# A sparse-aware graph layer on one core: lists of neighbours spread on chip, all transposes on TensorE, GpSimd's subtractions paced

## The chip, the cores and the metric

One core of a Trainium2 chip runs the whole kernel. The metric is the device time of one execution in microseconds; 2.7 us are 2% of it. Times inside the kernel are counted from the first instruction of one profiled execution.

## The reference

For x (2048 x 512) and an adjacency matrix adj (2048 x 2048) whose entries off the diagonal are nearly all zero, the reference computes, with 4-bit activations and 3-bit weights:

```python
h  = maximum(layernorm(x), 0)
hq = round(minimum(h / act_alpha, 1) * 15)
wq = round(abs(clip((W - mean(W)) / std(W) / wgt_alpha, -1, 1)) * 7) * sign(...)
support = relu(hq @ wq * scale)
sup = round(minimum(support / act_alpha2, 1) * 15)
x1 = x + adj @ sup * out_scale
out = x1 + attention(maximum(layernorm(x1), 0), adj)
```

The attention is masked by adj: a pair is masked unless adj truncates to at least one, and the diagonal's score is fixed. Where no entry of adj reaches one, each row attends to itself alone, and the last line is x1 plus its own normalised and rectified row. The kernel screens adj for such entries while it works, and a general branch behind the fast path computes the attention if one is met.

## The kernel before, in words

T = 16 blocks of P = 128 rows. The work has two stages.

**First stage.** For each block j, ScalarE rounds the normalised block to 16-bit integers (`round_h`, L552), it is transposed, VectorE bounds it into `h_qT` (`bound_hT`, L1044), TensorE multiplies with the weights (`support`, L1351), ScalarE applies the relu (`relu_sup`, L562), and VectorE writes the support twice, as a half in `sup_h` and as fp32 in `sup` (`quantise_sup`, L1057; the two semaphores are `sup_h_ready` and `sup_ready`). TensorE then adds block j's part to the first four output tiles, in banks 0 to 3 (`aggregate_first`, L1368): four matmuls with the adjacency's half-precision first part `hi` and four with the fp32 second part `lo`. Blocks 0 to 5 (TURN) are transposed on TensorE; blocks 6 to 15 by transposing DMAs on SyncE's queue (L457 to L465), between which that queue also loads tile 4.

A chunk of adj is 128 x 2048; the first stage's chunks are cut in four pieces of 512, numbered p. ScalarE copies piece p into `hi` (`split_piece`, L519), and then `lo = raw - hi` is formed, for pieces 1 to 9 by VectorE (L1062) and for pieces 0 and 10 to 19 by GpSimd (L751). Pieces 0 to 15 belong to the first four tiles, pieces 16 to 19 to tile 4. GpSimd starts a piece as soon as `hi` is there.

**Second stage.** Tiles 4 to 15 follow on TensorE in order. Eight are dense (`aggregate`, L1423): 16 matmuls with `hi`, 16 with `lo`. Their `lo` comes from VectorE's `split_lo` (L1113). Tiles 9, 11, 13 and 15 are sparse (`aggregate_picked`, L1399): of their 2048 neighbours only up to 48 in each of 8 spans (the lists, 32 in all) are fetched. During the first stage VectorE flags the columns that hold anything (`flag_half`, L1069, on halves of these tiles that ScalarE's queue loads, `load_half`). `list_values` turns flags into node numbers, TensorE transposes them inside tile 4 (`list_members`, L1385), and VectorE searches each list for its 48 largest numbers in six rounds (`find`, L1091). So the lists lie on 32 partitions, one each. A gather needs them down the 128 partitions, 12 columns of indices in `at_sb`: `find_places` (L1097) adds each list's offset, and SyncE writes the result to memory and reads it back in the other order (`turn_lists`, L429). GpSimd then gathers rows of adj and of the supports (`gather_rows`, L818; `gather_sup`, L829).

VectorE's, ScalarE's and GpSimd's orders of work are written out by hand (L1150 to L1337, L606 to L689, L759 to L870); each engine takes its instructions strictly in that order and waits on semaphores. On TensorE, turn j of the loop at L1469 issues support(j-1), half of aggregate_first(j-2), the transposes of block j where TensorE has them, and the other half.

## Time and profile before

| | |
|---|---|
| median of 3 runs | 136.79 us (136.31 to 140.98) |
| the profiled execution | 137.0 us, of which the span of the instructions is 135.1 |
| busy share of the span | TensorE 86%, VectorE 84%, ScalarE 71%, GpSimd 51% |
| granted TensorE clock, mean | 0.989 |

The span runs from the first to the last instruction; the 1.9 us around it are not in the trace. In rows, PE is TensorE's matmuls and transposes, PEld its weight loads, DVE VectorE, ACT ScalarE, POOL GpSimd, SP SyncE; a `q` behind an engine is its DMA queue. L12 is line 12 of the kernel before.

### The profile page before, as it was taken

What the parts mean: (1) busy time and instruction counts of PE and PEld (TensorE: products, weight loads), DVE (VectorE), ACT (ScalarE), POOL (GpSimd) and SP (SyncE); (2) the same over time, 40 slices, a digit from 0 to 9 for tenths busy, and PEclk for the clock granted to TensorE, in tenths of its full rate; (3) what the DMA queues carried; (4) which work ended last, traced back from release to release, by engine and by line L of the source; (5) the groups of instructions that cost most, each with busy time, mean ns of one, the idle gap of its engine ahead of it and who ended that gap; (6) DMA issues with size and microseconds to landing.
All of it is one profiled execution on the core that took longest, in us unless ns stands there. A gap on an engine that the chain in (4) does not pass through costs nothing.

```text
span 135.1 us, 1932 instructions
## 1 busy us (share of the span) xinstructions
PE 116.0 (86%) x558; PEld 70.2 (52%) x558; DVE 114.1 (84%) x249; ACT 96.2 (71%) x145; POOL 69.4 (51%) x104
## 2 busy tenths in 40 slices
PE   0199999969998599979999999999999999999700
PEld 0196445535544265534565757484855657648500
DVE  0689899939977996996899999999949999999990
ACT  3667967677749979754999997998807899936200
POOL 2464533143850853993000067997897897890120
PEclk9999999999999999999999999999999999999995
DMA  4999999997599999999697199813825333426422
GB/s 138 326 426 400 401 417 388 304 230 195 125 302 274 217 306 278 320 386 414 229 310 315 10 325 409 323 50 126 301 62 181 114 108 125 136 78 233 158 76 93
DMA packets 18288, 32.45 MB, mean 240 GB/s; under 512 B 7841, under 2 KB 10658, under 8 KB 16738
## 3 DMA queue, kind: packets, MB, share of 16 engines
q1 hardware_dynamic: 15730, 24.29, 53.1%
q10 hardware_dynamic: 1584, 5.64, 13.2%
q0 software_dynamic: 960, 2.36, 6.3%
q8 instruction: 6, 0.10, 0.3%
q14 instruction: 8, 0.07, 0.2%
HBM read 24.66 MB, written 6.30 MB: 229 GB/s over the span
## 4 chain that ended last, share of the span: by engine, by line
DVE 28%; issue 21%; POOL 18%; DMA 11%; PE 8%; ACT 4%; DVEq 0%; ACTq 0%; POOLq 0%
POOL narrow L836 6%; DMA raw<-adj_t 6%; DVE st L1015 6%; POOL raw L824 4%; POOL rs L743 4%; PE acc L1361 4%; DVE ring L1122 4%; DVE x_sb L1260 4%; DMA h_iT<-h_i 3%; DVE sup_h L1059 2%; DVE most L1072 2%; DVE lo L1115 2%; ACT z_sup L567 2%; PE acc L1374 2%; PE acc L1379 2%
## 5 line engine op out<-in xcount | busy, mean ns | idle before, releaser
L1441 PE MATMUL acc<-sup,lo 128*128 128x512 f32 x128 | 32.0, 402 | 0.0
L1435 PE MATMUL acc<-sup_h,hi 128*128 128x512 f16 x128 | 29.0, 380 | 0.0
L1441 PEld LDWEIGHTS acc<-sup,lo 128*128 128x128 f32 x128 | 24.0, 188 | 5.7
L540 ACT ACTIVATE junk<-raw,below 128x2048 uint8<-128x2048 f32 x12 | 23.9, 1994 | 0.4
L824 POOL DMA_INDIRECT raw<-adj_g,at_sb x12 | 11.9, 993 | 19.6 <-DMA at_sb<-at_d 16.5
L1379 PE MATMUL acc<-sup,lo 128*128 128x512 f32 x64 | 21.6, 448 | 0.3 <-DVE sup L1060 0.3
L1435 PEld LDWEIGHTS acc<-sup_h,hi 128*128 128x128 f16 x128 | 11.9, 98 | 15.4 <-issue 2.2
L1015 DVE BATCH_NORM_STATS2 st<-x_sb 128x6 f32<-128x512 f32 x29 | 19.4, 685 | 0.4
L1361 PE MATMUL acc<-w_q,h_qT 128*128 128x512 bf16 x64 | 16.5, 383 | 3.2 <-DVE h_qT L1055 3.1
L836 POOL DMA_INDIRECT narrow<-sup_d,at_sb x12 | 16.8, 1403 | 3.7 <-issue 3.7
L1374 PE MATMUL acc<-sup_h,hi 128*128 128x512 f16 x64 | 17.1, 380 | 1.5 <-DVE sup_h L1059 1.5
L743 POOL TENSOR_TENSOR rs<-ve,minus_half 128x2 f32<-128x2 f32 (+2 forms) x16 | 14.3, 895 | 6.4 <-DVE ve L1025 6.1
L1115 DVE TENSOR_TENSOR lo<-raw,hi 128x2048 fp32r<-128x2048 f32 x7 | 16.0, 2283 | 1.8 <-ACT hi L532 1.8
L532 ACT ACTIVATE hi<-raw 128x2048 f16<-128x2048 f32 x7 | 13.3, 1906 | 5.4 <-PE acc L1379 3.4
L567 ACT ACTIVATE z_sup<-acc,cn 128x512 int16<-128x512 f32 x16 | 10.9, 681 | 7.5 <-PE acc L1361 7.5
L755 POOL TENSOR_TENSOR lo<-raw,hi 128x512 fp32r<-128x512 f32 x11 | 12.9, 1187 | 6.0 <-ACT hi L525 6.0
L1379 PEld LDWEIGHTS acc<-sup,lo 128*128 128x128 f32 x64 | 11.9, 189 | 4.5 <-DVE sup L1060 0.9
L559 ACT ACTIVATE h_i<-x_sb,nb,rs 128x512 int16<-128x512 f32 x14 | 11.1, 807 | 2.7 <-POOL nb L786 2.6
L589 ACT ACTIVATE ring<-x_sb,mv 128x512 f32<-128x512 f32 x15 | 10.0, 710 | 3.7 <-DVE ve L1025 2.7
L525 ACT ACTIVATE hi<-raw 128x512 f16<-128x512 f32 x20 | 12.3, 617 | 0.0
L1122 DVE SCALAR_TENSOR_TENSOR ring<-ring,rs,x_sb 128x512 f32<-128x512 f32 x15 | 10.6, 750 | 2.0 <-POOL rs L743 2.0
L583 ACT ACTIVATE wide<-narrow 128x1536 fp32r<-128x1536 f16 x4 | 5.9, 1487 | 7.6 <-DMA narrow<-sup_d,at_sb 7.6
(117 smaller groups left out, 154.6 us busy)
## 6 DMA issues: line engine op xcount, KB each, us to landing
raw<-adj_t SPq DMA_DIRECT2D x11, 1024.0 KB, 5.5
raw<-adj_t ACTq DMA_DIRECT2D x8, 512.0 KB, 4.9
out<-ring SPq DMA_DIRECT2D x15, 256.0 KB
x_sb<-x SPq DMA_DIRECT2D x3, 1024.0 KB, 14.0
sup_d<-sup_h SPq DMA_DIRECT2D x4, 512.0 KB
w_sb<-weight SPq DMA_DIRECT2D x4, 258.0 KB, 4.2
raw<-adj_t ACTq DMA_DIRECT2D x1, 1024.0 KB, 5.5
x_sb<-x SPq DMA_DIRECT2D x1, 512.0 KB, 5.8
```

Source lines behind the costliest of these rows:

```text
L540: nc.scalar.activation(junk[:, :], raw[:, k % RAW, :], ACT.Relu, bias=below[:, :], accum_out=screen[:, k:k + 1]).then_inc(screened, 1)
L743: nc.gpsimd.tensor_tensor(rs[:, a:a + m], ve[:, a:a + m], minus_half[:, 0:m], ALU.pow).then_inc(r_ready, 1)
L824: nc.gpsimd.indirect_dma_start(picked(n)[:, j * P:(j + 1) * P], None, adj_g, bass.IndirectOffsetOnAxis(ap=at_sb[:, 0, n * BLOCKS + j:n * B ...
L836: nc.gpsimd.indirect_dma_start(narrow[:, n, j * D:(j + 1) * D], None, sup_d, bass.IndirectOffsetOnAxis(ap=at_sb[:, 1, n * BLOCKS + j:n * B ...
L1015: return nc.vector.bn_stats(st[:, t, :], x_sb[:, t, :])
L1115: nc.vector.tensor_tensor(lo[:, k % PARTS, :], raw[:, k % RAW, :], hi[:, k % PARTS, :], ALU.subtract).then_inc(lo_ready, 1)
L1122: nc.vector.scalar_tensor_tensor(ring[:, t % RING, :], ring[:, t % RING, :], rs[:, t:t + 1], x_sb[:, t, :], ALU.mult, ALU.subtract).then_i ...
L1361: ins = nc.tensor.matmul(ps_S[j % 2][:, :], h_qT[:, j % 2, k * P:(k + 1) * P], w_q[:, k, :], start=(k == 0), stop=(k == KD - 1))
L1374: nc.tensor.matmul(acc[t][:, :], part(hi, k % PARTS, at), sup_h[:, j, :], start=(j == 0), stop=False)
L1379: ins = nc.tensor.matmul(acc[t][:, :], part(lo, k % PARTS, at), sup[:, j, :], start=False, stop=(j == T - 1))
L1435: nc.tensor.matmul(bank[:, cols], part(hi, k % PARTS, j), sup_h[:, j, cols], start=(j == 0), stop=False)
L1441: ins = nc.tensor.matmul(bank[:, cols], part(lo, k % PARTS, j), sup[:, j, cols], start=False, stop=(j == T - 1))
```

## The change

The lists: VectorE's last round writes the found numbers to a bf16 copy; TensorE multiplies it with a 0/1 matrix (`spread`), four matmuls of 32 rows by 48 columns into bank 7, inside tile 5; VectorE masks each partition's own turn out of 16, reduces, and adds offsets into `at_sb`. Nothing goes through memory. GpSimd builds the constants behind groups 10 and 12 of its first-stage loop.

The subtractions: GpSimd's piece p waits for `sup_ready` of block p (pieces 16 to 19: of all 16), and GpSimd also takes tile 5's `lo`, in four pieces, instead of VectorE. VectorE's subtractions become a scalar_tensor_tensor (times 1.0, minus) instead of a tensor_tensor.

The transposes: all blocks on TensorE. Tile 4's load moves from SyncE to ScalarE's queue, rounding blocks 12 to 15 comes one turn later, and ScalarE's split of tile 6 stands one screen earlier.

```diff
@@ SyncE
-            def turn_lists():
-                sp.wait_ge(found_ready, 2)
-                sp.dma_start(at_d.rearrange("y (q s) -> q y s", s=PICKED), found_at[0:S * LISTS, :, :]).then_inc(at_out, 16)
-                sp.wait_ge(at_out, 16)
-                for y in range(2):
-                    sp.dma_start(at_sb[:, y, :]..., at_d[y]...).then_inc(at_in, 16)
-            for j in range(TURN, T):
-                wait_h(sp, j)
-                if j >= TURN + SLOTS:
-                    wait_hT(sp, j - SLOTS)
-                sp.dma_start_transpose(h_iT[:, j % SLOTS, :, :], h_i[:, j % SLOTS, :]).then_inc(h_turned[j % SLOTS], 16)
-                if j == 11:
-                    load_adj(GT)
             load_adj(GT + 1)
...
-            turn_lists()
@@ ScalarE
-                for t in (j + 1, j + 2, j + 3):
-                    if t < T and t == j + (1 if t < AHEAD else 2 if t < FURTHER else 3):
+                for t in (j + 1, j + 2):
+                    if t < T and (t < AHEAD and t == j + 1 or t >= AHEAD and t == j + 2):
                         round_h(t)
...
-                if j == 8:
-                    act.dma_start(raw[:, 3, :], adj_t[3]).then_inc(adj_in[3], 16)
+                if j in (8, 12):
+                    k = 3 if j == 8 else GT
+                    act.dma_start(raw[:, k, :], adj_t[k]).then_inc(adj_in[k], 16)
...
             screen_ones(3)
+            split_hi(6)
             screen_ones(4)
-            split_hi(6)
@@ GpSimd, in the loop over first_ln
                 if a == 10:
...
+                    pool.wait_ge(wq_ready, KD)
+                    nc.gpsimd.memset(steps[:, 0, :], float(SPAN + 1)).then_inc(steps_zero, 1)
+                    nc.gpsimd.memset(steps[:, 1, :], float(SPAN)).then_inc(steps_zero, 1)
+                    nc.gpsimd.iota(list_base[:, 2:2 + S], ...).then_inc(steps_ready, 1)
+                    nc.gpsimd.memset(spread[0:S * LISTS, :, :], 0.0).then_inc(spread_zero, 1)
+                    pool.wait_ge(steps_zero, 2)
+                    nc.gpsimd.affine_select(out=steps[:, :, :], ...).then_inc(steps_ready, 1)
+                if a == 12:
+                    pool.wait_ge(spread_zero, 1)
...
+                    nc.gpsimd.affine_select(out=by_list, ...).then_inc(spread_ready, 1)
...
-            for p in POOL_LO[1:]:
+            for p in [p for p in POOL_LO if p >= 10]:
+                pool.wait_ge(sup_ready, min(p + 1, T))
                 lo_of_piece(p)
+            for q in range(4):
+                wait_hi(pool, GT + 1)
+                cols = slice(q * PIECE, (q + 1) * PIECE)
+                nc.gpsimd.tensor_tensor(lo[:, (GT + 1) % PARTS, cols], raw[:, (GT + 1) % RAW, cols],
+                                        hi[:, (GT + 1) % PARTS, cols], ALU.subtract).then_inc(lo_five, 1)
@@ VectorE
             def bound_hT(j):
-                if j < TURN:
-                    dve.wait_ge(hqT_in_psum, j + 1)
-                    turned = psT_i[j % 2]
-                else:
-                    dve.wait_ge(h_turned[j % SLOTS], 16 * ((j - TURN) // SLOTS + 1))
-                    turned = h_iT[:, j % SLOTS, :, :].rearrange("p k i -> p (k i)")
+                dve.wait_ge(hqT_in_psum, j + 1)
...
+            def list_offsets():
+                nc.vector.tensor_reduce(turn[:, :], ident.rearrange("p (l u) -> p u l", u=DEEP), AX_X,
+                                        ALU.add).then_inc(offsets_ready, 1)
+                dve.wait_ge(steps_ready, 2)
+                chain(nc.vector.tensor_reduce(list_base[:, 0:2], steps[:, :, :], AX_X, ALU.add))
+                nc.vector.tensor_scalar(list_base[:, 2:2 + S], list_base[:, 2:2 + S], list_base[:, 0:1], None,
+                                        ALU.add).then_inc(offsets_ready, 1)
+            def place_lists():
+                dve.wait_ge(offsets_ready, 2)
+                dve.wait_ge(lists_spread, 1)
+                chain(nc.vector.tensor_tensor(of_turn[:, :, :], acc[7][:, 0:S * PICKED]..., turn..., ALU.mult))
+                chain(nc.vector.tensor_reduce(placed[:, :], of_turn[:, :, :], AX_X, ALU.add))
+                nc.vector.tensor_tensor(at_sb[:, 0, :]..., placed..., list_base..., ALU.add).then_inc(at_ready, 1)
+                nc.vector.tensor_scalar(at_sb[:, 1, :], placed[:, :], list_base[:, 1:2], None, ALU.add).then_inc(at_ready, 1)
...
             lo_of_piece(8)
             flag_half(0)
+            list_offsets()
...
             list_values()
-            split_lo(5)
             take_members()
             for r in range(PICKED // 8):
                 find(r)
-            find_places()
+            place_lists()
@@ TensorE
+            def spread_lists():
+                pe.wait_ge(found_ready, 1)
+                pe.wait_ge(spread_ready, 1)
+                pe.wait_ge(z_ready, T)
+                rows = slice(0, S * LISTS)
+                for n in range(S):
+                    ins = nc.tensor.matmul(acc[7][:, n * PICKED:(n + 1) * PICKED], spread[rows, n, :], found_16[rows, :],
+                                           start=True, stop=True)
+                ins.then_inc(lists_spread, 1)
@@ aggregate(t)
+                if t == 7:
+                    pe.wait_ge(at_ready, 2)
...
-                    if t == GT:
-                        list_members()
-                    wait_lo(pe, k)
+                        if t == GT and j == 6:
+                            list_members()
+                        if t == GT + 1 and j == 12:
+                            spread_lists()
+                    if k > GT + 1:
+                        wait_lo(pe, k)
                     for j in range(T):
+                        if k == GT and j % 4 == 0:
+                            wait_lo_piece(pe, 4 * GT + j // 4)
+                        if k == GT + 1 and j % 4 == 0:
+                            pe.wait_ge(lo_five, j // 4 + 1)
...
-                if j < TURN:
+                if j < T:
                     aggregate_first(j - 2, range(GT // 2))
                     transposes(j)
                     aggregate_first(j - 2, range(GT // 2, GT))
```

## Rows read from the trace of the kernel before

**Rows 1.** The page's slices: TensorE's busy tenths in 40 equal parts.

```profile
PE   0199999969998599979999999999999999999700
```

**Rows 2.** Timeline of TensorE, first parts of tiles 4, 5, 6: start us, us, instruction.

```profile
62.44 3.63 PE L1435 MATMUL acc<-sup_h,hi 128*128 128x512 f16 x16
...
69.99 3.63 PE L1435 MATMUL acc<-sup_h,hi 128*128 128x512 f16 x16
...
77.11 3.63 PE L1435 MATMUL acc<-sup_h,hi 128*128 128x512 f16 x16
```

**Rows 3.** Waits, longest first: engine, line, waited for: us, times, longest.

```profile
POOL raw L824 <- DMA at_sb<-at_d: 16.5, 1, 16.5
```

**Rows 4.** Timeline of TensorE, supports 5, 7, 8, 11 and 15; idle time before in brackets.

```profile
25.68 1.04 PE L1361 MATMUL acc<-w_q,h_qT 128*128 128x512 bf16 x4
...
32.33 1.04 PE L1361 MATMUL acc<-w_q,h_qT 128*128 128x512 bf16 x4
...
34.99 1.04 PE L1361 MATMUL acc<-w_q,h_qT 128*128 128x512 bf16 x4
...
45.20 1.04 PE L1361 MATMUL acc<-w_q,h_qT 128*128 128x512 bf16 x4 [1.19 <-DVE h_qT L1055]
...
56.30 1.04 PE L1361 MATMUL acc<-w_q,h_qT 128*128 128x512 bf16 x4
```

**Rows 5.** Timeline at the first stage's end: VectorE's last copy, TensorE's last matmuls.

```profile
59.12 0.93 DVE L1059 TENSOR_SCALAR sup_h<-z_sup 128x512 f16<-128x512 int16 x1
...
61.40 1.20 PE L1379 MATMUL acc<-sup,lo 128*128 128x512 f32 x4 [0.25 <-DVE sup L1060]
```

**Rows 6.** Timeline of VectorE, bounding blocks 6, 10, 11 and copying support 9.

```profile
29.32 0.29 DVE L1055 TENSOR_SCALAR h_qT<-h_iT 128x512 bf16<-128x512 int16 x1 [2.37 <-DMA h_iT<-h_i]
...
40.84 0.29 DVE L1055 TENSOR_SCALAR h_qT<-h_iT 128x512 bf16<-128x512 int16 x1 [1.00 <-DMA h_iT<-h_i]
...
41.44 0.29 DVE L1059 TENSOR_SCALAR sup_h<-z_sup 128x512 f16<-128x512 int16 x1 [0.31 <-ACT z_sup L567]
...
44.85 0.28 DVE L1055 TENSOR_SCALAR h_qT<-h_iT 128x512 bf16<-128x512 int16 x1
```

**Rows 7.** Timeline of turn 4, which has its transposes on TensorE.

```profile
24.54 0.40 PE L1347 MATMUL acc<-ident,h_i 128*128 128x128 bf16 x4
...
24.77 0.59 PE L1374 MATMUL acc<-sup_h,hi 128*128 128x512 f16 x2
...
24.98 0.42 DVE L1055 TENSOR_SCALAR h_qT<-acc 128x512 bf16<-128x512 int16 x1
...
25.32 0.28 DVE L1059 TENSOR_SCALAR sup_h<-z_sup 128x512 f16<-128x512 int16 x1
25.52 0.42 DVE L1060 TENSOR_SCALAR sup<-z_sup 128x512 fp32r<-128x512 int16 x1
```

**Rows 8.** Groups by line, shapes apart: busy us, mean ns, idle before, releaser.

```profile
L755 POOL TENSOR_TENSOR lo<-raw,hi 128x512 fp32r<-128x512 f32 x11 | 12.9, 1187 | 6.0 <-ACT hi L525 6.0
...
L567 ACT ACTIVATE z_sup<-acc,cn 128x512 int16<-128x512 f32 x16 | 10.9, 681 | 7.5 <-PE acc L1361 7.5
...
L1122 DVE SCALAR_TENSOR_TENSOR ring<-ring,rs,x_sb 128x512 f32<-128x512 f32 x15 | 10.6, 750 | 2.0 <-POOL rs L743 2.0
...
L1066 DVE TENSOR_TENSOR lo<-raw,hi 128x512 fp32r<-128x512 f32 x9 | 6.2, 684 | 0.0
...
L1055 DVE TENSOR_SCALAR h_qT<-h_iT 128x512 bf16<-128x512 int16 x10 | 2.8, 284 | 3.4 <-DMA h_iT<-h_i 3.4
...
L1055 DVE TENSOR_SCALAR h_qT<-acc 128x512 bf16<-128x512 int16 x5 | 2.1, 421 | 0.1
```

**Rows 9.** Timeline of VectorE, the list search's first and last instruction but two.

```profile
66.94 0.41 DVE L1088 CAST members<-acc 32x256 f32<-32x256 bf16 x1
...
73.13 0.23 DVE L1101 TENSOR_SCALAR found_at<-found,base 32x48 int32<-32x48 f32 x1
```

**Rows 10.** The halves' loads on ScalarE's queue (L370): us from issue to landing.

```profile
DMA to landing us min/median/max: 4.0/4.9/8.6
```

More of the change, by code:

```diff
@@ L39, with gnn_kernel @@
 PICKED = 48
-def gnn_kernel(nc, x, adj, adj_t, adj_u, adj_g, weight, pairs, wq_t, bq, wk_t, bk, is_pair, sup_d, at_d, out):
+def gnn_kernel(nc, x, adj, adj_t, adj_u, adj_g, weight, pairs, wq_t, bq, wk_t, bk, is_pair, sup_d, out):
     N, D = x.shape
@@ L55, in gnn_kernel @@
     EARLY = 2
-    TURN = 6
-    AHEAD, FURTHER = 8, 12
+    AHEAD = 8
     SLOTS = 4
@@ L142, in gnn_kernel @@
         nb = sb("nb", [P, T], F32)
-        h_iT = over("h_iT", [P, SLOTS, KD, P], I16, w_at + 4 * (D + 8))
         junk = over("junk", [P, CHUNK], U8, w_i_at)
@@ L153, in gnn_kernel @@
         found = over("found", [P, PICKED], F32, w_at + 4 * SPAN)
-        found_at = over("found_at", [P, 2, PICKED], I32, w_at + 4 * SPAN + 4 * PICKED)
+        found_16 = over("found_16", [P, PICKED], BF16, w_at + 4 * SPAN + 4 * PICKED)
+        spread_at = w_at + 4 * (D + 8)
+        spread = over("spread", [P, S, P], BF16, spread_at)
+        of_turn = over("of_turn", [P, S * BLOCKS, DEEP], F32, spread_at + 2 * S * P)
+        small_at = spread_at + 2 * S * P + 4 * S * PICKED
+        turn = over("turn", [P, DEEP], F32, small_at)
+        placed = over("placed", [P, S * BLOCKS], F32, small_at + 64)
+        list_base = over("list_base", [P, 2 + S], F32, small_at + 128)
+        steps = over("steps", [P, 2, LISTS - 1], F32, small_at + 160)
         row = 4 * N
@@ L238, in gnn_kernel @@
         hqT_in_psum = sem("hqT_in_psum")
-        h_turned = [sem(f"h_turned{b}") for b in range(SLOTS)]
         hqT_ready = sem("hqT_ready")
@@ new lines, in _ @@
+                if a == 12:
+                    pool.wait_ge(spread_zero, 1)
+                    by_list = spread[0:S * LISTS, :, :].rearrange("q n (l u) -> q n l u", u=DEEP)
+                    nc.gpsimd.affine_select(out=by_list, in_=by_list, compare_op=ALU.not_equal, fill=1.0, base=0,
+                                            pattern=[[-LISTS, S], [-1, LISTS], [0, DEEP]], channel_multiplier=1).then_inc(spread_ready, 1)
+                    nc.gpsimd.tensor_tensor(cc(C_OUT0), cc(C_RSC), scs(S_SCALE), ALU.mult).then_inc(const_part, 1)
+                    pool.wait_ge(const_part, 3)
+                    nc.gpsimd.tensor_scalar(cc(C_OUT), cc(C_OUT0), 1.0 / ACT_LEVELS, scs(S_AA2), ALU.mult,
+                                            ALU.mult).then_inc(const_out, 1)
+                    nc.gpsimd.tensor_scalar(cc(C_NEG), cc(C_OUT0), -1.0 / ACT_LEVELS, scs(S_AA2), ALU.mult,
+                                            ALU.mult).then_inc(const_out, 1)
+                    for p in [p for p in POOL_LO if GT < p < 10]:
+                        pool.wait_ge(sup_ready, p + 1)
+                        lo_of_piece(p)
@@ L1094, in find @@
                 chain(nc.vector.max(found[rows, cols], members[rows, :]))
+                if r == PICKED // 8 - 1:
+                    nc.vector.tensor_copy(found_16[rows, :], found[rows, :]).then_inc(found_ready, 1)
                 chain(nc.vector.match_replace(members[rows, :], found[rows, cols], members[rows, :], 0.0))
[L1097 to L1105 removed]
+                if r == PICKED // 8 - 1:
+                    nc.vector.tensor_reduce(beyond[rows, 1:2], members[rows, :], AX_X, ALU.max).then_inc(beyond_ready, 1)
```

86 lines of the change are left out of this document (35 added, 51 removed).

## The prediction

> **What bounds the kernel now.** I read the page's slices first: TensorE stands at 9 tenths or more from slice 18 almost to the end [rows 1]. The timeline of TensorE then shows how full that stretch is. Tile 4 begins at 62.44 us, tile 5 at 69.99, tile 6 at 77.11 [rows 2]: a dense late tile takes 7.12 us, tile 4 takes 7.55 because the two list transposes sit in it (0.43 more), and nothing is idle between them. So from 62.44 us on TensorE is the bound, and only what makes its first matmul of tile 4 start earlier, or what is added to or taken from TensorE after it, moves the end.
>
> The waits point elsewhere: their longest entry is GpSimd's first gather, 16.5 us for the lists to come back through memory [rows 3]. That is the wait that the change's first part removes, and I count it as nothing: the gathers feed tile 9, TensorE goes through tiles 4 to 8 without a gap meanwhile, and [rows 2] shows no stretch to pull in.
>
> What is left is the first stage. I call turn j the time from support(j) to support(j+1) on TensorE. Without transposes a turn with no stall takes 34.99 - 32.33 = 2.66 us (12 matmuls: 4 of support, 8 of the aggregate, 0.89 per four) [rows 4]. From support(5) at 25.68 to tile 4 at 62.44 are 36.76 us. Ten turns of 2.66, one support with aggregate 14 (2.66), four first-part matmuls (0.89) and the last four with the gap behind them (62.44 - 61.40 = 1.04 [rows 2, 5]) make 31.2. So 5.6 us of the first stage are stalls, and two places show where they arise [rows 4, 6]: support(11) waits 1.19 us for VectorE's bounded block, which itself waited for the transposing DMA (1.00 us for block 10). At the end VectorE's half copy of support 15 takes 0.93 us where 0.28 is usual [rows 5, 7], while GpSimd subtracts, and TensorE waits.
>
> **The change part by part.**
>
> *Ten transposes on TensorE.* Turns 5 to 14 gain four transposes each. In the turns that have them now, the aggregate's next matmul starts 0.23 us behind the first transpose (24.77 - 24.54) [rows 7], so a turn becomes 2.89 us. If TensorE were never held up, tile 4 would begin at 25.68 + 10 x 2.89 + 4.59 = 59.2, which is 3.2 us earlier. That is the most the first stage can give back, and two things stand against it.
>
> The row shows four transposes in 0.40 us and the next matmul 0.23 behind their start [rows 7]. The Trainium skill (TensorE: Matmul & The Clock Gate, Part 4: PE-mode transpose) has a transpose of this size at about 275 ns in a kernel's context. Were they not overlapped, that would be, as an estimate from that page, 1.1 us a turn and some 9 us over ten turns. The row decides against it; it stays below as a rival with a small chance and a price from rows.
>
> *VectorE up to support 11.* It is nearly full there. Block 6 is bounded at 29.32 and block 11 at 44.85, with waits of 1.00 and 0.31 between: 14.22 us of work [rows 6]. The change adds 137 ns for each of five blocks read from PSUM (421 instead of 284 ns [rows 8]), 0.69 in all. The new subtraction form is not shown at this size; its nearest row is the other three-operand instruction, 750 against 684 ns [rows 8], 0.07 for each of pieces 5 to 9, 0.33 in all (bounds 0 and 0.66). The list offsets are three small instructions; the nearest row is 0.23 [rows 9], so 0.65 with their waits (bounds 0.45 and 1.2). That is 15.9 us. It can begin earlier than now: transposes of block 6 follow support(5) and half an aggregate, 25.68 + 0.89 + 0.89 = 27.46, and the bounding starts 0.44 behind them (24.98 - 24.54 [rows 7]), at 27.90. VectorE also has to wait for the transposes of blocks 7 and 8, which I put at 0.6 together. Block 11 is then bounded at 44.4, and support(11) starts 0.35 later (45.20 - 44.85 [rows 4, 6]), at 44.75, against 45.20: 0.45 us gained of the 3.2.
>
> *The turns with GpSimd's pieces.* From piece 10 on GpSimd's subtraction waits for sup(j). VectorE bounds block j+1 before it copies support j, and bounding now waits for transposes that TensorE issues behind the second-part matmuls of block j-1. So there is a ring: transposes to bounding 0.44, to the half copy 0.34, to the full copy 0.20, its 0.42 [rows 7], about 0.08 to GpSimd, a piece 1.19 [rows 8], 0.06 to TensorE, two matmuls 0.45, and the next transposes: 3.18 us a turn where TensorE alone needs 2.89. The piece is the term to doubt: below, it is hidden wholly and the ring falls under 2.89; above, each piece waits for one more VectorE copy of 0.42 and the ring is 3.6. I take its row, since all eleven pieces average 1.19 beside a busy VectorE. Going on from block 11 at 44.4: sup(10) is done at 45.4, piece 10 at 46.6, transposes of block 12 at 47.1, of block 15 three rings later at 56.7, support(15) at 57.8 (now 56.30). Behind it there is no aggregate left to hide the piece: support ends 58.7, relu 0.68 [rows 8], two copies 0.62, piece 15 done at 61.4, and the last four matmuls with their gap 1.04: tile 4 at 62.5. Now it is 62.44. What pacing gives VectorE (0.28 instead of 0.93 for the copy, and the like for the full copy) is paid back by the piece that now starts only behind it. This term is +0.1 us, with bounds -3.2 and, five pieces 0.42 later, +2.1.
>
> *Behind tile 4.* Four small matmuls spread the lists inside tile 5. The nearest row is the pair of list transposes, 7.55 - 7.12 = 0.43 us [rows 2]; I take 0.43 (bounds 0.2 and 1.0). Eight waits more stand between second-part matmuls of tiles 4 and 5; already met, they cost almost nothing (the three such waits of a clean turn fit into its 2.66 [rows 4]); I take 0.1, bounds 0 and 1. Are they met? GpSimd goes from piece 15 at 61.4 through four pieces of tile 4 to 66.2, where tile 4's second parts begin about 62.5 + 0.43 + 3.5 (16 matmuls of 0.22) = 66.4 and need only the first of them; tile 5's four end at 71 and are needed at 74.0. Should that cover of 3 us go, tile 5 is late by the rest.
>
> The list search takes 73.13 - 66.94 = 6.2 us on VectorE [rows 9]. With the list transposes moved to the seventh matmul of tile 4 it runs from about 64.4 to 70.6, and the spread matmuls stand at the thirteenth of tile 5, at 72.9: met, 2.3 us to spare. VectorE then stands idle until they are done (73.3), with tile 6's second parts and the residuals queued behind; four small instructions (0.23 each with their waits, 1.2 us) and four times 0.684 for tile 6 [rows 8, 9] end at 77.2, needed at 81.1.
>
> *Costed at nothing.* GpSimd's constants for the lists, hidden by its own idle time before the pieces; rounding blocks 12 to 15 a turn later on ScalarE, hidden by the two turns until their transposes (a delay beyond 5 us would go to TensorE one to one); tile 4's load on ScalarE's queue and tile 5's load earlier on SyncE's, both freed by the transposes that leave the queues; ScalarE's new order of tile 6 and a screen, hidden by a tile's 7.12 us.
>
> *The sum*, against the profiled execution's own 137.0 us (span 135.1): +0.1 + 0.43 + 0.1 = +0.6, 137.6. That execution stands 0.2 above the median of 136.79, so I forecast 137.4 us. About 2% (2.7 us) is what a measurement of this kernel can tell from no change, so this is none.
>
> **The rivals.**
>
> *TensorE runs free.* The pieces come out of the ring, because VectorE is handed its supports early enough; turns take 2.89 us and tile 4 begins at 59.2 to 60. For it: the ring exceeds TensorE's turn by only 0.29. Against: the last piece has nothing to hide behind. Time: 136.8 - 3.2 + 0.5 = 134.1 to 135.
>
> *The lists come late to TensorE.* In tile 4 the list transposes stand nine matmuls earlier than now, and in tile 5 TensorE waits for the search. The halves' loads land within 4.0 to 8.6 us [rows 10]; by the ring's times the relu ahead of the last one ends at 53.0, so it lands by 61.6 and its flags are there about 63, where tile 4 asks for them at 64.0. Behind that each microsecond stops TensorE for one: a landing 3.7 us behind the slowest of now costs 2.7, and the time is 140.1 us. For it: SyncE and ScalarE now load tiles 4 and 5 together with the last halves. Against: the transposing DMAs are gone.
>
> *Transposes held apart.* The two list transposes cost tile 4 0.43 us [rows 2]; four at that price are 0.86 a turn instead of 0.23, and ten turns 6.3 more than the free ones: tile 4 at 65.5, 137.0 - 0.2 + 3.1 + 0.5 = 140.4. Against it: the 0.23 is the same instruction in the same place. This is how the figure of the Trainium skill's page above (TensorE: Matmul & The Clock Gate, Part 4: PE-mode transpose) would come to bear.
>
> *Pacing does not do what it says.* A piece still meets the next turn's copies; each meeting costs 0.65 on the half copy [rows 5, 7] and, I estimate, as much on the full one; two or three of them inside the ring are 3 us: 140.4.
>
> **How the numbers follow.** The forecast 0.66, all of it within 2%. TensorE free 0.22: 0.12 faster by over 2%, 0.10 within. Lists late 0.08, pacing 0.03 and transposes 0.01 count as slower. Faster 0.12, same 0.76, slower 0.12. The range reaches to the free case, 134.2, and up to 139.6, where the ring's upper end (+2.1) and most of the late lists lie.
>
> **What would show it.** Right: supports 12 to 15 some 3.2 us apart, TensorE waiting for GpSimd's subtraction there; bounding at about 420 ns; the half copies all near 0.28; tile 4 at 62 to 63, tile 5 as long as tile 4 (7.5), the gathers starting some 4 us earlier and nobody gaining by it. Wrong: tile 4 before 61, turns under 3.0, or a TensorE gap behind tile 4.

## The result and the profile after

The kernel after takes 137.97 us (median of ten runs, 137.59 to 139.78) against 136.99 for the kernel before (ten runs, 135.44 to 141.22). The ratio is 1.0124, 95% interval 1.0086 to 1.0161: slightly slower, and no change by the 2% bound. Ratios, here and below, leave out the executions that are more than 1.5% above the fastest of their kernel, and medians keep them, so the quotient of the two medians is smaller. The profiled execution of the kernel after took 139.37 us (span 137.6). It began late: support 5 starts at 26.97 us where [rows 4] has 25.68. In the profiles of this study it starts anywhere from 25.2 to 27.7 us, with the same work ahead of it in nearly all of them, so times are counted from support 5 below.

TensorE's timeline after, answering to [rows 2, 4, 5] (start, us, instruction, idle time before it):

```profile
26.97 1.04 PE L1374 MATMUL acc<-w_q,h_qT 128*128 128x512 bf16 x4
...
36.06 1.04 PE L1374 MATMUL acc<-w_q,h_qT 128*128 128x512 bf16 x4
38.97 1.04 PE L1374 MATMUL acc<-w_q,h_qT 128*128 128x512 bf16 x4
42.56 1.04 PE L1374 MATMUL acc<-w_q,h_qT 128*128 128x512 bf16 x4 [0.54 <-DVE h_qT L1051]
46.30 1.04 PE L1374 MATMUL acc<-w_q,h_qT 128*128 128x512 bf16 x4 [0.68 <-DVE h_qT L1051]
49.84 1.04 PE L1374 MATMUL acc<-w_q,h_qT 128*128 128x512 bf16 x4
53.16 1.04 PE L1374 MATMUL acc<-w_q,h_qT 128*128 128x512 bf16 x4
56.48 1.04 PE L1374 MATMUL acc<-w_q,h_qT 128*128 128x512 bf16 x4
59.82 1.04 PE L1374 MATMUL acc<-w_q,h_qT 128*128 128x512 bf16 x4
...
64.64 1.69 PE L1461 MATMUL acc<-sup_h,hi 128*128 128x512 f16 x7
...
72.09 2.98 PE L1461 MATMUL acc<-sup_h,hi 128*128 128x512 f16 x13
75.00 0.27 PE L1413 MATMUL acc<-found,spread 32*128 32x48 bf16 x4
...
79.50 3.63 PE L1461 MATMUL acc<-sup_h,hi 128*128 128x512 f16 x16
```

The reader is to see three things. Up to support 9 a turn with its transposes takes 2.9 to 3.1 us (38.97 - 36.06 is the shorter kind). Supports 10 and 11 wait for VectorE's bounding. From support 11 on the turns are 3.3 to 3.5 us, with no idle time in front of the supports: the wait sits elsewhere in the turn. From support 5 to tile 4 are 37.67 us, before 36.76. Tile 4 then takes 7.45 us (before 7.55), tile 5 with the spread matmuls 7.41 (before 7.12), and the rest is as long as before: 58.1 us from tile 6 to the end, 58.0 before. The sum is 0.91 - 0.10 + 0.29 + 0.1 = 1.2 us, on 137.0 us of the profiled execution before: 138.2, beside the median of 137.97. The ratio stands for more, some 1.7 us (0.0124 of 136.2, the median of the six executions of before that it keeps); the other 0.5 us isn't placed by the two profiles.

Where the turns got long shows in the timeline of all engines over one of them, between the second-part matmuls of block 13 and of block 14 ([rows 7] has such a turn without GpSimd in it):

```profile
58.14 0.70 PE L1392 MATMUL acc<-sup,lo 128*128 128x512 f32 x2 [0.18 <-POOL lo L743]
...
58.68 0.40 PE L1360 MATMUL acc<-ident,h_i 128*128 128x128 bf16 x4
...
59.12 0.42 DVE L1051 TENSOR_SCALAR h_qT<-acc 128x512 bf16<-128x512 int16 x1 [1.24 <-PE acc L1360]
...
59.46 0.28 DVE L1055 TENSOR_SCALAR sup_h<-z_sup 128x512 f16<-128x512 int16 x1
59.66 0.42 DVE L1056 TENSOR_SCALAR sup<-z_sup 128x512 fp32r<-128x512 int16 x1
...
60.16 1.16 POOL L743 TENSOR_TENSOR lo<-raw,hi 128x512 fp32r<-128x512 f32 x1 [2.17 <-DVE sup L1056]
...
61.46 0.49 PE L1392 MATMUL acc<-sup,lo 128*128 128x512 f32 x1
```

Each line waits for the one above it, and the last is the first of the next turn: 61.46 - 58.14 = 3.32 us. VectorE waits 1.24 us for TensorE's transposes, GpSimd 2.17 for VectorE's copy, TensorE 0.18 for GpSimd's piece.

Waits after (engine, line, waited for: us, times, longest), beside [rows 3]:

```profile
POOL lo L743 <- DVE sup L1056: 10.4, 6, 2.2
...
DVE h_qT L1051 <- PE acc L1360: 6.8, 7, 1.2
...
POOL raw L825 <- DVE at_sb L1118: 4.3, 1, 4.3
```

GpSimd's 16.5 us for the lists are 4.3. Only some 4 of these 12 us are lists that come earlier: the gathers begin 12.1 us behind tile 4's start (76.78 - 64.64) where it was 16.2 (78.67 - 62.44). The rest is GpSimd's new work on tile 5, which ends at 72.46. Groups by line after (busy us, mean ns, idle before), beside [rows 8]:

```profile
L1051 DVE TENSOR_SCALAR h_qT<-acc 128x512 bf16<-128x512 int16 x15 | 6.3, 422 | 7.0 <-PE acc L1360 6.8
...
L1062 DVE SCALAR_TENSOR_TENSOR lo<-raw,hi 128x512 fp32r<-128x512 f32 x9 | 6.1, 682 | 0.0
L1055 DVE TENSOR_SCALAR sup_h<-z_sup 128x512 f16<-128x512 int16 x16 | 4.6, 288 | 1.8 <-ACT z_sup L554 1.8
```

Bounding takes 422 ns, the half copies are at 288 (they are 426 on the mean before), and the new subtraction costs what the old one did (682 against 684).

### The profile page after: what moved, and what is told of

Its sections match the earlier page's. It is cut to its first block, busy times and chain, and to the rows that moved or that the text cites. A ratio compares the mean times of both kernels' runs of the same rounds, so it can differ in the third digit from the quotient of the medians.

```text
span 137.6 us, 2049 instructions
## 1 busy us (share of the span) xinstructions
PE 120.4 (88%) x602; PEld 71.4 (52%) x602; DVE 111.7 (81%) x254; ACT 96.1 (70%) x145; POOL 74.8 (54%) x105
## 4 chain that ended last, share of the span: by engine, by line
PE 68%; DVE 8%; issue 7%; ACT 4%; POOL 4%; DVEq 0%; ACTq 0%; POOLq 0%
PE acc L1474 21%; PE acc L1461 20%; PE acc L1374 8%; PE acc L1392 7%; PE acc L1387 6%; POOL lo L743 3%; DVE st L1016 2%; PE acc L1360 2%; PE acc L1442 2%; ACT junk L529 1%; PE acc L1436 1%; ACT h_i L546 1%; ACT hi L514 1%; DVE st L1287 1%; DVE x_sb L1284 1%
## 5 line engine op out<-in xcount | busy, mean ns | idle before, releaser
L1474 PE MATMUL acc<-sup,lo 128*128 128x512 f32 x128 | 32.0, 402 | 0.0
L1461 PE MATMUL acc<-sup_h,hi 128*128 128x512 f16 x128 | 29.4, 380 | 0.0
L1392 PE MATMUL acc<-sup,lo 128*128 128x512 f32 x64 | 24.3, 466 | 1.0 <-POOL lo L743 0.9
L731 POOL TENSOR_TENSOR rs<-ve,minus_half 128x2 f32<-128x2 f32 (+2 forms) x16 | 16.6, 1042 | 8.2 <-DVE ve L1026 8.0
L825 POOL DMA_INDIRECT raw<-adj_g,at_sb x12 | 15.1, 1261 | 7.4 <-DVE at_sb L1118 4.3
L1387 PE MATMUL acc<-sup_h,hi 128*128 128x512 f16 x64 | 18.7, 379 | 0.2 <-DVE sup_h L1055 0.2
L1374 PE MATMUL acc<-w_q,h_qT 128*128 128x512 bf16 x64 | 17.3, 398 | 1.4 <-DVE h_qT L1051 1.2
L837 POOL DMA_INDIRECT narrow<-sup_d,at_sb x12 | 13.8, 1151 | 3.7 <-issue 3.7
L1128 DVE SCALAR_TENSOR_TENSOR lo<-raw,hi 128x2048 fp32r<-128x2048 f32 x6 | 13.7, 2283 | 0.0
L1051 DVE TENSOR_SCALAR h_qT<-acc 128x512 bf16<-128x512 int16 x15 | 6.3, 422 | 7.0 <-PE acc L1360 6.8
L716 POOL TENSOR_SCALAR nm<-mv 128x2 f32<-128x2 f32 x7 | 2.2, 317 | 17.4 <-DVE ve L1031 17.4
L1273 DVE SCALAR_TENSOR_TENSOR x_sb<-acc,cn,x_sb 128x512 f32<-128x512 f32 x15 | 10.9, 746 | 0.6 <-PE acc L1474 0.6
```

Of the source, the lines that this page charges most:

```text
L731: nc.gpsimd.tensor_tensor(rs[:, a:a + m], ve[:, a:a + m], minus_half[:, 0:m], ALU.pow).then_inc(r_ready, 1)
L825: nc.gpsimd.indirect_dma_start(picked(n)[:, j * P:(j + 1) * P], None, adj_g, bass.IndirectOffsetOnAxis(ap=at_sb[:, 0, n * BLOCKS + j:n * B ...
L837: nc.gpsimd.indirect_dma_start(narrow[:, n, j * D:(j + 1) * D], None, sup_d, bass.IndirectOffsetOnAxis(ap=at_sb[:, 1, n * BLOCKS + j:n * B ...
L1128: nc.vector.scalar_tensor_tensor(lo[:, k % PARTS, :], raw[:, k % RAW, :], 1.0, hi[:, k % PARTS, :], ALU.mult, ALU.subtract).then_inc(lo_re ...
L1374: ins = nc.tensor.matmul(ps_S[j % 2][:, :], h_qT[:, j % 2, k * P:(k + 1) * P], w_q[:, k, :], start=(k == 0), stop=(k == KD - 1))
L1387: nc.tensor.matmul(acc[t][:, :], part(hi, k % PARTS, at), sup_h[:, j, :], start=(j == 0), stop=False)
```

## The experiments

Four theories stand against each other for the 0.9 us of the first stage. R: the ring shown above. C: contention of GpSimd and VectorE, which the pacing only keeps away. W: turns with transposes on TensorE are simply that long. V: VectorE's amount of work ahead of block 11. All results in one table, in us, from each profiled execution (S is support) and from the runs; e5, e9 and e11 are versions built up from e2. In some rows S11 is 0.2 late because the record of its first matmul is missing; the sum is not touched by it.

| kernel | S5 to S11 | S11 to S15 | S15 to tile 4 | S5 to tile 4 | tile 4 to end | median of runs | ratio to before (95%) |
|---|---|---|---|---|---|---|---|
| before | 19.52 | 11.10 | 6.14 | 36.76 | 72.7 | 136.99 | |
| after | 19.33 | 13.52 | 4.82 | 37.67 | 73.0 | 137.97 | 1.0124 (1.0086 to 1.0161) |
| e1 unpaced | 19.60 | 12.64 | 5.04 | 37.28 | 72.9 | 137.56 | 1.007 (1.0023 to 1.0117) |
| e2 pace earlier | 19.60 | 11.67 | 4.47 | 35.74 | 73.0 | 135.90 | 1.0009 (0.9956 to 1.0062) |
| e3 copies first | 20.15 | 12.27 | 4.82 | 37.24 | 72.9 | 137.23 | 1.0089 (1.0026 to 1.0153) |
| e4 DMA transposes | 19.69 | 14.75 | 6.15 | 40.59 | 72.7 | 139.69 | |
| e6 transposes first | 19.61 | 12.22 | 4.81 | 36.64 | 72.8 | 137.12 | 1.0079 (1.0035 to 1.0123) |
| e7 lists late | 19.60 | 13.27 | 4.81 | 37.68 | 74.5 | 139.44 | 1.0249 (1.0154 to 1.0344) |
| e8 lists by memory | 18.71 | 12.86 | 5.04 | 36.61 | 72.8 | 136.97 | 1.0057 (0.9998 to 1.0116) |
| e10 offsets later | 18.70 | 13.51 | 4.83 | 37.04 | 72.8 | 137.52 | 1.0194 (1.008 to 1.0308) |
| e5 vector relief | 18.68 | 11.66 | 4.48 | 34.82 | 72.8 | 135.04 | 0.9908 (0.987 to 0.9947) |
| e9 flags later | 17.82 | 12.19 | 4.71 | 34.72 | 72.8 | 134.79 | 0.9855 (0.9799 to 0.9911) |
| e11 all | 17.82 | 11.99 | 4.81 | 34.62 | 73.1 | 134.62 | 0.9919 (0.9878 to 0.996) |
| before again | 19.68 | 11.13 | 6.14 | 36.95 | 74.1 | 138.08 (one run) | |

The ratios scatter because the runs of the kernel before do (135.07 to 145.0 over the study); the stretches of the trace and the medians of the edited kernels carry the comparison.

**e1: no pacing.**

```diff
             for p in [p for p in POOL_LO if p >= 10]:
-                pool.wait_ge(sup_ready, min(p + 1, T))
                 lo_of_piece(p)
```

> GpSimd's pieces 10 to 19 no longer wait for the full copy of a support; all else is as after the change. The measure is the time from support(5) to tile 4 on TensorE, 37.7 us after the change and 36.8 before. Theory R (the paced piece closes a ring: transposes, bounding, half copy, full copy, piece, second-part matmuls, 3.3 us a turn): the ring is cut, supports 12 to 15 come 2.9 to 3.1 us apart, and the last piece no longer starts behind the last copy, so tile 4 comes 35.0 to 36.5 us behind support(5) and the time is 135.2 to 136.8. Rival C (contention: the pacing is what kept VectorE's copies short, and without it they grow by as much as the ring costs): half copies of 0.9 us instead of 0.28 in most turns, tile 4 at 37 or more, 137.3 to 138.5. Rival W (a turn with four transposes on TensorE simply takes 3.3 us): supports 12 to 15 still 3.3 apart with short copies, 137.5 to 138.2.

Both R and C had a part. The turns fell to 2.9 us, but the copies grew and TensorE stopped for them. The timeline, all engines:

```profile
45.86 2.31 POOL L743 TENSOR_TENSOR lo<-raw,hi 128x512 fp32r<-128x512 f32 x2
...
45.95 1.21 DVE L1054 TENSOR_SCALAR sup_h<-z_sup 128x512 f16<-128x512 int16 x1
47.09 1.37 DVE L1055 TENSOR_SCALAR sup<-z_sup 128x512 fp32r<-128x512 int16 x1
...
48.52 0.73 PE L1391 MATMUL acc<-sup,lo 128*128 128x512 f32 x2 [0.69 <-DVE sup L1055]
...
50.23 1.04 PE L1373 MATMUL acc<-w_q,h_qT 128*128 128x512 bf16 x4
...
53.14 1.04 PE L1373 MATMUL acc<-w_q,h_qT 128*128 128x512 bf16 x4
```

Two pieces back to back make a half copy 1.21 us (0.28 alone) and a full copy 1.37 (0.42 alone); S11 to S12 is 3.91 (4.1 with the missing record of support 11), the next turn 2.91. The Trainium skill (SBUF — State Buffer, Who interferes with whom) says that a VectorE copy of this kind can need the port pair that GpSimd uses, that the later one is then blocked until the first is through, and that a reduction on VectorE is never hurt. The rows agree: the half copy ends at 47.16, just behind the first piece's 1.16 us from 45.86, and the flags stay at 1.21 us beside pieces.

The collisions come back at the end of the stage, where six pieces run in a row: the full copies of supports 14 and 15 take 1.37 and 1.38 us, and from support 15 to tile 4 are 5.04 us, more than with the pacing (4.82).

**e2: each piece paced by the support before.**

```diff
-                pool.wait_ge(sup_ready, min(p + 1, T))
+                pool.wait_ge(sup_ready, p if p < T else T)
```

> GpSimd's piece p waits for the full copy of support p-1 instead of p (pieces 16 to 19 as after the change), so a piece still starts behind a copy but one turn earlier. R: the ring is cut without collisions; supports 12 to 15 come 2.9 to 3.0 us apart, half copies stay near 0.28, the last piece is ready before its matmuls ask for it, tile 4 comes 35.0 to 36.0 us behind support(5), and the time is 135.2 to 136.3. C: the same as R, since the pieces still start behind a copy. W: supports 12 to 15 stay 3.3 apart, 137.3 to 138.2 (the last piece alone may give back 0.5).

R held: 35.74 us, 135.90. TensorE's timeline:

```profile
49.23 1.04 PE L1374 MATMUL acc<-w_q,h_qT 128*128 128x512 bf16 x4
...
52.13 1.04 PE L1374 MATMUL acc<-w_q,h_qT 128*128 128x512 bf16 x4
...
62.42 1.69 PE L1461 MATMUL acc<-sup_h,hi 128*128 128x512 f16 x7
```

Turns of 2.90 us with all transposes in them rule out W. One half copy, beside the first paced piece, still takes 1.21 us (from 45.92), and the turn from support 11 to 12 is some 3.2; the others are near 0.28. One index in one wait is worth 1.9 us from support 5 to tile 4 and 2.1 in the median. Four transposes cost a turn 0.24 us (2.90 against 2.66 in [rows 4]), as the prediction had them. The Trainium skill (TensorE: Matmul & The Clock Gate, Part 4: PE-mode transpose) has about 275 ns for one in a kernel's context, which for four would be, as an estimate, 1.1 us. This trace does not agree with adding it up.

**e3: copies ahead of bounding.**

```diff
-                if j < T:
-                    bound_hT(j)
                 if j <= T:
                     quantise_sup(j - 1)
+                if j < T:
+                    bound_hT(j)
```

> In VectorE's turns 11 to 16 the two copies of support j-1 go ahead of the bounding of block j; GpSimd's waits stay as after the change. R: the copies no longer wait behind the transposes, so the ring is cut at another place; supports 12 to 15 come 2.9 to 3.0 us apart, the end of the stage (support 15 to tile 4, 4.8 us) stays, tile 4 comes 35.5 to 36.5 us behind support(5), the time is 135.7 to 136.8. C: the pieces now run beside the bounding instead of beside the flags; the bounding grows from 0.42 to about 1 us and nothing is gained, 137.5 to 138.5. W: 3.3 us a turn, 137.5 to 138.2.

37.24, outside what each theory expected. Turns of 2.9 appear (S11 to S13), bounding stays at 0.42 us, but two new stalls take the gain: support 11 comes 0.6 later, behind copies, and a wait for ScalarE enters the path (timeline of ScalarE, then TensorE):

```profile
50.98 1.99 ACT L529 ACTIVATE junk<-raw,below 128x2048 uint8<-128x2048 f32 x1
...
52.97 0.67 ACT L554 ACTIVATE z_sup<-acc,cn 128x512 int16<-128x512 f32 x1
...
54.69 1.04 PE L1374 MATMUL acc<-w_q,h_qT 128*128 128x512 bf16 x3 [0.72 <-DVE h_qT L1051]
```

A screen of 1.99 us stands ahead of a relu on ScalarE; with the copies first, bounding waits for that relu too.

**e6: transposes ahead of the aggregate.**

```diff
+                    if j > 10:
+                        transposes(j)
                     aggregate_first(j - 2, range(GT // 2))
-                    transposes(j)
+                    if j <= 10:
+                        transposes(j)
                     aggregate_first(j - 2, range(GT // 2, GT))
```

> After the change, with one move on TensorE: in turns 11 to 15 the transposes of block j are issued ahead of both halves of the aggregate instead of between them. VectorE's order and GpSimd's pacing (piece p behind support p) stay. R: the transposes no longer wait for the second-part matmuls, so the ring is cut a third way: supports 12 to 15 come 2.9 us apart although every piece still waits for its own support; the end of the stage stays at 4.8; tile 4 at 35.6 to 36.2 behind support(5) instead of 37.7, the time 135.9 to 136.5. Rival P (it is the late piece itself, not the place of the transposes, that stops TensorE): supports 3.3 apart with TensorE waiting for lo, 137.5 to 138.2. Rival W: 3.3 apart with TensorE busy, the same time.

TensorE's timeline at supports 12 to 15:

```profile
48.69 1.04 PE L1374 MATMUL acc<-w_q,h_qT 128*128 128x512 bf16 x4
...
51.60 1.04 PE L1374 MATMUL acc<-w_q,h_qT 128*128 128x512 bf16 x4
...
54.51 1.04 PE L1374 MATMUL acc<-w_q,h_qT 128*128 128x512 bf16 x3
...
57.82 1.04 PE L1374 MATMUL acc<-w_q,h_qT 128*128 128x512 bf16 x4
```

The ring is cut a third way: S12, S13 and S14 come 2.91 us apart with the pacing untouched. The sum of 36.64 is 0.4 over what R expected, because the same screen makes a relu late, and with it the copies, one piece and TensorE, which waits for that piece in the aggregate (S14 to S15 3.31).

**e4: DMA transposes back.** The edit restores blocks 6 to 15 on SyncE's DMA queue, with their rounding order, as before the change.

> Blocks 6 to 15 are transposed by SyncE's DMAs again, as before the change, with the rounding of blocks 12 to 15 a turn earlier as there; lists, pacing and tile 5's pieces as after the change. R: transposes no longer wait for second-part matmuls, so there is no ring: support 11 comes 19.5 to 20.0 us behind support(5) with VectorE the bound, then turns of 2.7 to 2.9, tile 4 at 35.5 to 36.5, and the time is 135.7 to 136.8. W: the same. C: the same as R as long as the copies stay short. If the lists or the waits of the second stage are what costs (rival L), tile 4 comes earlier but the time stays at 137.5 or more.

Up to support 14 as R expected (S11 at 19.69, turns of 2.7 to 3.0). Then block 15's transpose came late, and TensorE stood 3.64 us. VectorE's timeline at its bounding:

```profile
59.93 0.29 DVE L1067 TENSOR_SCALAR h_qT<-h_iT 128x512 bf16<-128x512 int16 x1 [4.73 <-DMA h_iT<-h_i]
```

The ten transposing DMAs from issue to landing, block 15's being the slowest (issued at 48.3):

```profile
DMA to landing us min/median/max: 2.6/4.4/11.6
```

The four runs reach from 136.91 to 140.95 us, and the profiled one is the longest of them; why its last DMA landed so late isn't shown. So this run does not price the transposes alone, but it shows what they risk. Rival L gets nothing from it: tile 4 to the end takes 72.7 us with lists and pacing as after the change, the same as before.

**Before, again** (unchanged).

> The kernel before, unchanged, for a second profile of it: its executions spread far wider (135.1 to 144.4 us in 25 runs) than those after the change. Theory T (the transposing DMAs land at a time that varies, and the first stage waits for each of them): support 5 to tile 4 differs from the first profile's 36.8 us by what TensorE waits for h_qT on late DMAs, and the rest of the kernel agrees within 0.5. Rival O (the start, the loads of the weights and x, varies): the time up to support(5) differs, 36.8 stays. Neither can be told if this execution comes out at 136.5 to 137.5.

It took 138.08 us, and neither theory was right: the start and the first stage agree with the first profile, and the end is 1.4 us later. The chain of work that ended last, behind 62 us:

```profile
62.33 17.13 issue
79.72 1.24 POOL raw L824
...
100.97 1.05 POOL rs L743
...
102.85 0.74 DVE ring L1122
...
126.90 0.67 DVE x_sb L1260
```

The chain runs from the flags through the search and the trip through memory (the 17.13 us that the row books as issue, while GpSimd waits for the lists) to the gathers, to GpSimd's inverse roots behind them, and to VectorE's results; VectorE starts the residual of tile 14 at 126.81, 1.5 us after TensorE had it ready (tile 15 starts at 125.06, and the residual can start 0.20 behind that). In the first profile of before the same two meet to 0.05 us (TensorE, then VectorE):

```profile
125.27 0.28 PE L1409 MATMUL acc<-sup_h,high 128*128 128x256 f16 x1
...
125.47 0.75 DVE L1260 SCALAR_TENSOR_TENSOR x_sb<-acc,cn,x_sb 128x512 f32<-128x512 f32 x1
```

What differs is the trip itself. In both profiles SyncE issues the write of the lists 11.1 us behind tile 4's start. It lands after 1.9 us in the first and after 3.1 in the second, and GpSimd's wait for the lists is 16.5 and 17.8 us. So some 1.2 of the 1.4 us are that one write; why it took longer isn't shown. In the kernel after, the chain runs along TensorE.

**e8: transposes alone, lists through memory.** The kernel before with only the transposes part of the change (and the loads and rounding that go with it).

> The kernel before with the transposes part of the change alone: all blocks on TensorE, tile 4's load on ScalarE's queue, the rounding order of the change. The lists go through memory, GpSimd's pieces are not paced, VectorE subtracts tile 5. Its first stage should be that of e1_unpaced (37.3 us from support 5 to tile 4); what differs from e1 (137.56 us) is the lists and tile 5. Theory N (the prediction's: behind tile 4 TensorE sets the end and the round trip is worth nothing): tile 4 to the last instruction 72.7 us, as in the first profile of before, and 0.3 less than e1 for the spread matmuls that are missing: 137.1 to 137.5, within 1 us of each other. Theory L (the chain through flags, lists, memory, gathers, roots and results ended together with TensorE's in the first profile of before, and 1.5 us behind it in the second): VectorE is late for the residual of tile 14, tile 4 to the last instruction takes 73.2 to 74.5, and the time is 137.6 to 139.0 with a wider spread than e1.

N held: 72.8 from tile 4 to the end, 136.97 us, although the profiled execution is the longest of the ten (138.88, with support 5 at 27.65). The round trip through memory costs nothing here, where its write landed after 1.4 us; even so the two chains meet again (residual of tile 14 at 127.29, TensorE's tile 15 at 127.10). Together with e1 this splits the first stage: transposes alone 36.61 (before 36.76), with lists on chip and tile 5 on GpSimd 37.28, with pacing 37.67. The middle step of 0.67 is about what the list offsets cost (0.63 in e10).

**e7: lists late.**

```diff
-                        if t == GT + 1 and j == 12:
+                        if t == GT + 2 and j == 1:
                             spread_lists()
...
-            place_lists()
...
             split_lo(6)
+            place_lists()
             residual(0, GT)
```

> After the change, with the four spread matmuls in tile 6 (behind its second matmul) instead of tile 5, and VectorE's placing of the lists behind its subtraction of tile 6. The first gather starts some 4 us later than after the change, later than before the change too when both are counted from support(5) (53 us there, 50 after). Prediction's reading (the round trip through memory was hidden, arrival of the lists has slack): no gap on TensorE from tile 4 to the end, the time as after the change, 137.6 to 138.3. Rival S (the lists' arrival decides, or their earlier arrival gave something back that hid in the sum): a wait on TensorE at tile 9, 11, 13 or 15 for high, wide or rest, and 139 or more.

It lost 1.5 us, but not as rival S had it: TensorE never waits for gathered rows. Its one wait behind tile 4, in TensorE's timeline:

```profile
89.44 3.92 PE L1474 MATMUL acc<-sup,lo 128*128 128x512 f32 x16 [0.63 <-DVE lo L1128]
```

What stands behind it, in the waits of VectorE (us, times, longest):

```profile
DVE of_turn L1110 <- PE acc L1413: 3.4, 1, 3.4
```

VectorE stood 3.4 us for the spread matmuls, and its work behind them came late: tile 7 takes 8.01 us on TensorE instead of 7.12, and at the end VectorE reaches the residual of tile 14 at 128.12, 0.8 us after TensorE had it ready. The gathers' own slack isn't isolated by this run.

**e10: list offsets later.**

```diff
-            list_offsets()
             stats(14)
...
             list_values()
+            list_offsets()
             take_members()
```

> After the change, with one move: VectorE's three list-offset instructions (0.65 us) stand behind the list values, where VectorE waits for TensorE. Ring and pacing stay. If VectorE's work bounds up to support 11 (theory V), support 10 no longer waits, support 11 comes 18.6 to 18.8 us behind support(5) instead of 19.3, the turns behind it stay at 3.3, tile 4 comes at 37.0 to 37.2 instead of 37.7, and the time is 137.2 to 137.6. If the ring takes the gain back (rival: what VectorE saves is waited for at the first paced piece, since that piece stands behind GpSimd's roots), support 11 comes at 18.7 but tile 4 at 37.5 to 37.7, 137.7 to 138.2.

V held: S11 at 18.70, tile 4 at 37.04, 137.52 us; the turns behind stay at 3.3.

**e5, e9, e11: towards a faster version.** e5 is e2 with the offsets moved as in e10 and piece 8 on GpSimd:

```diff
-    POOL_LO = [0] + list(range(10, 4 * (GT + 1)))
+    POOL_LO = [0, 8] + list(range(10, 4 * (GT + 1)))
...
+                    lo_of_piece(8)
...
             quantise_sup(8)
-            lo_of_piece(8)
             flag_half(0)
-            list_offsets()
             stats(14)
```

> Built on e2_pace_earlier (each piece waits for the support one earlier). VectorE loses two items ahead of block 11: the list offsets (three instructions, 0.65 us with waits) move behind the list values, where VectorE waits for TensorE anyway, and piece 8 (0.68 us) goes to GpSimd, behind its constants of group 10. In e2, supports 10 and 11 still waited 0.56 and 0.89 us for VectorE's bounding, and support 11 came 19.4 us behind support(5); TensorE alone would need 17.4. Theory V (VectorE's amount of work bounds up to support 11): those waits shrink by 1.3 together, support 11 comes 18.0 to 18.4 us behind support(5), tile 4 at 34.4 to 34.9, and the time is 134.5 to 135.2. Rival G (piece 8 on GpSimd meets VectorE's copies or delays GpSimd's roots, so that VectorE's gain is lost): support 11 at 19 or more, 135.5 to 136.2. Rival D (ahead of block 11 it is not VectorE's work but the rounding on ScalarE or x that is late): support 11 stays at 19.4, 135.7 to 136.0.

V held for the time (34.82, 135.04 us); the wait at support 11 shrank less than expected (0.69 us left). e9 moves the flag in front of block 11 behind it, and every later flag by one turn:

```diff
             normalise(first_no(15), stats(15))
-            flag_half(1)
...
-                if j <= T - 1:
-                    flag_half(j - 9)
-                elif j == T:
-                    flag_half(7)
+                flag_half(j - 10)
...
-                        if t == GT and j == 6:
+                        if t == GT and j == 12:
```

> Built on e5_vector_relief (135.04 us). VectorE's second flag goes behind the bounding of block 11 and every later flag one turn later; the list transposes stand at the thirteenth matmul of tile 4 instead of the seventh. In e5, TensorE still waited 0.69 us for the bounding of block 11, behind the flag of 1.21. Theory V (VectorE's order there is the last stall of the first stage): no wait at support 11, tile 4 comes 34.0 to 34.4 us behind support(5), 134.2 to 134.7 us. Rival F (the flags that now end later hold up the list values, so TensorE waits at the list transposes, or the halves' loads come late on ScalarE's queue): the 0.69 comes back at tile 4 or tile 5, 134.9 to 135.8. Rival X (piece 10 then meets the copies of support 10, which grow to 1.2 and 1.4): the stall stays, 135.0.

The wait at support 11 went, and S11 to S12 grew to 3.48: piece 10, behind GpSimd's roots, is late instead, and TensorE waits 0.33 us for it. Tile 4 comes at 34.72, where V expected 34.0 to 34.4. e11 adds e6's order of transposes from block 12 on to e9:

> Built on e9_flags_later (134.79 us), with the transposes of blocks 12 to 15 ahead of the aggregate instead of inside it. In e9 support 11 no longer waits, but support 12 comes 3.48 us behind it: piece 10 stands behind GpSimd's roots, and the transposes of block 12 behind that piece's matmuls. R (the place of the transposes makes a late piece reach the next support): support 12 comes 2.9 to 3.1 behind support 11, tile 4 34.1 to 34.4 behind support(5) instead of 34.7, and 134.2 to 134.6 us. Rival P (TensorE waits for piece 10 itself, in its own matmuls): the wait only moves into the aggregate of block 10, tile 4 stays at 34.6 to 34.8, 134.7 to 135.0.

Rival P by the trace: the wait moved into the aggregate and tile 4 stays at 34.62, with S11 to S12 at 3.25 us; the median of 134.62 lies between the two forecasts. The three versions lie within 0.4 us of each other, some 3 us below the kernel after. They are 0.8 to 1.5% faster than the kernel before, with intervals clear of 1 but inside the 2% bound, so they don't count as faster by it; a stall of 0.3 to 0.6 us around piece 10 stays.

## Why the prediction was right, and where it was not

The forecast of no change by the 2% bound came in, 137.4 against 137.97 us. The bound is wide for it: +0.6 was forecast and +1.2 measured in the profiles, and anything up to 2.7 would have counted as no change. The mechanism it rested on, the ring, was right and is shown: three different cuts (e1, e2, e6) bring the turns to 2.9 us, and the one with the smallest side effect (e2) gives back 1.9 us. Two terms of the sum and one reading were off.

- *The first stage* was the term that missed: +0.1 forecast, +0.91 measured. The largest part is the ring, forecast at 3.18 us and measured at 3.32. Of its legs, transposes to bounding (0.44), to the half copy (0.34), to the full copy (0.20), its 0.42 and 0.08 to GpSimd came to the hundredth, and the piece took 1.16 for 1.19. Two legs were short: GpSimd to TensorE is 0.14, not 0.06, and from the second-part matmuls to the next transposes pass 0.54, not 0.45. From support 11 to 15 that is 13.52 us where the prediction's steps give 13.05. VectorE up to support 11 gave 19.33 for 19.07: its work was sized well (15.8 us for 15.9), but bounding block 6 began 0.18 later than said, the waits were 0.70 for 0.6, and support 11 started 0.47 behind its bounding instead of 0.35. The end of the stage took 4.82 for 4.7.
- *VectorE's load ahead of block 11* was named, but the cure was not seen: the offsets cost 0.63 us on the path (e10), as good as the 0.65 of the estimate, while the new subtraction cost nothing where 0.33 was allowed.
- *The spread matmuls* took 0.29 us for 0.43, and the waits in tiles 4 and 5 show no cost: tile 4 is 0.10 shorter.
- *"From 62.44 us on TensorE is the bound"* was read from the slices and TensorE's timeline alone. The chain of work that ended last was not used, and it passes through the lists. In the profile of before both chains ended together, in its second one the lists' chain ended 1.5 us behind. That the round trip is worth nothing held all the same in e8, where its write was quick. In an execution like the second profile the change would take away, as an estimate, some 1.1 us (74.1 against 73.0 from tile 4 to the end). So the term of nothing has no slack under it in these two profiles: it holds while the write lands as fast as in the first. How many runs of before are like the second isn't known.
- Of the rivals, *TensorE runs free* did not occur: its turns of 2.9 us need the pacing one support earlier (e2), and its tile 4, 33.5 to 34.3 us behind support 5, isn't reached by any version (34.62 in e11). *Lists late* did not occur either: the list transposes wait for nothing in tile 4. *Transposes held apart* was wrong: four cost a turn 0.24 us (e2). *Pacing fails* was wrong: the half copies are all near 0.28. Without pacing (e1) its price appears: three full copies of 1.37 to 1.38 and half copies of 1.21, 0.69 and 0.39.
- Tile 4 came at 64.64 us, or 63.35 without the late start, where 62 to 63 was said, so that sign was missed by the 0.8 us of the first stage; tile 5 is as long as tile 4 (7.41 and 7.45), as said. The gathers begin 12.1 us behind tile 4's start where it was 16.2, some 4 us earlier as said.

## What to carry to other kernels

A wait that paces one engine by another's result closes a loop with whatever that result waits for: follow the order of each engine once around before choosing the event, and pace by the one before if there is slack, since one step earlier kept the engines apart behind the first piece and brought the turns to 2.9 us. Read the chain that ended last together with the busy slices: an engine that is busy to the end can share the end with a second chain. A gain for one engine pays only as far as the next stall (e9 and e11 moved 0.7 us of VectorE's wait to GpSimd's piece and kept 0.1 and 0.2).

## What the hardware showed that was not expected

- Transposing DMAs of 128 x 512 16-bit elements landed 2.7 to 6.7 us after issue in the first profile of before, 2.9 to 6.6 in the second and up to 11.6 in e4, where one alone cost TensorE 3.6 us. The kernels with them ran from 135.07 to 145.0 us (before) and 136.91 to 140.95 (e4); those with every transpose on TensorE stay within 2.4 us (after 137.59 to 139.78, e8 136.51 to 138.88, e5 134.48 to 135.64). Among the latter e8 keeps the lists' trip through memory. That the DMAs make the spread is shown by a profile for e4 alone.
- The small write of the lists to memory landed after 1.4, 1.9 and 3.1 us in three profiles (e8, before, before again), and the 1.2 us between the last two are most of the 1.4 us by which that kernel's two profiles end apart.
- A GpSimd subtraction makes a VectorE copy from 0.28 to as much as 1.21 and from 0.42 to 1.37 us, but leaves a reduction at 1.21 and bounding from PSUM at 0.42.
- The reverse: issuing a gather takes GpSimd 0.95 us, but 2.50 (from 83.98, in before) and 2.38 (from 90.72, in the kernel after) beside VectorE's subtraction of 128 x 2048, which takes 2.28 from 83.38 and from 89.99.
